# The four tiles of x on GpSimd's DMA queue instead of SyncE's

## The edit

The four loads of x are taken out of SyncE's queue and issued by GpSimd, right after its first memset. The order of the other loads in SyncE's queue is unchanged, as is every wait.

```
@@ block.sync
-            def load_x(t):
-                sp.dma_start(xs[:, t, :], x[t]).then_inc(x_loaded[t], 16)
-
             load_wv0(0)
             load_wo0(1)
             load_wv0(1)
             load_wv(1)
             load_wo(1)
-            load_x(0)
             load_wo(2)
             load_wv(2)
-            load_x(1)
-            load_x(2)
             load_wo(3)
             load_wv(3)
-            load_x(3)
             for e in range(C):
                 sp.dma_start(wq_raw[:, e, :], wq_t[e]).then_inc(wq_loaded[e], 16)
@@ block.gpsimd
             pool.memset(ones[:], 1.0).then_inc(ones_ready, 1)
+            for t in range(TT):
+                pool.dma_start(xs[:, t, :], x[t]).then_inc(x_loaded[t], 16)
             pool.memset(ident[:], 0.0).then_inc(ident_ready, 1)
```

## What the kernel has to compute

```
x = x + cross_attention(LN(x), ctx, ctx)       # Wq, Wk, Wv, Wo: 512 x 512; ctx: 8192 x 512
x = x + linear_attention(LN(x))
x = x + experts_and_convolution(LN(x))
```

## Where the time went without the edit

| | |
|---|---|
| time, median of 3 runs | 529.69 us (529.39 to 529.84) |
| the profiled execution: time, span | 529.33 us, 527.2 us |
| TensorE matmul busy | 522.1 us, 99% of the span |
| TensorE weight loads busy | 434.0 us, 82% |
| VectorE, ScalarE, GpSimd busy | 371.5, 241.4, 244.0 us |
| chain of waits that ended last | TensorE 98%, VectorE 1%, issue 1% |
| HBM | 54.55 MB read, 2.10 MB written, 107 GB/s over the span |
| queues with transfers | q1 (SyncE) 56.53 MB, q10 (ScalarE) 0.13 MB |

### One profiled run, no edit

How to read it: one execution, slowest core, us unless ns; L and a number is a source line. 1 busy time by engine, 2 the same in 40 slices (tenths; PEclk the granted TensorE clock), 3 DMA queues, 4 the chain that set the end, 5 groups by cost and what they waited for, 6 DMA issues and landing times.

```text
span 527.2 us, 6971 instructions
## 1 busy us (share of the span) xinstructions
PE 522.1 (99%) x2524; PEld 434.0 (82%) x2524; DVE 371.5 (70%) x620; ACT 241.4 (46%) x387; POOL 244.0 (46%) x159
## 2 busy tenths in 40 slices
PE   9999999999999999999999999999999999999997
PEld 8888888888888888888888888888888888888885
DVE  5573768866668776566878544999967368539897
ACT  5743434745445454454545444656555332541210
POOL 3725006331211312233144342348439939897992
PEclk9999999999999999999999999999999999999999
DMA  8821223332422233422322212243340404741102
GB/s 297 323 72 49 80 96 104 116 124 81 159 81 80 81 113 129 151 89 80 130 111 80 81 46 76 80 161 98 104 158 1 139 22 141 251 150 60 60 1 80
DMA packets 17607, 57.10 MB, mean 108 GB/s; under 512 B 2083, under 2 KB 2595, under 8 KB 16806
## 3 DMA queue, kind: packets, MB, share of 16 engines
q1 hardware_dynamic: 17430, 56.53, 30.2%
q10 hardware_dynamic: 144, 0.13, 0.1%
HBM read 54.55 MB, written 2.10 MB: 107 GB/s over the span
## 4 chain that ended last, share of the span: by engine, by line
PE 98%; DVE 1%; issue 1%; POOL 0%; DVEq 0%; POOLq 0%
PE bank L1450 26%; PE bank L1568 11%; PE bank L1579 11%; PE bank L1569 11%; PE bank L1580 11%; PE bank L1570 11%; PE bank L1581 11%; PE bank L1500 2%; PE bank L1440 1%; PE bank L1709 1%; PE bank L1461 1%; PE bank L1475 0%; DVE xs L1389 0%; PE bank L1698 0%; PE bank L1761 0%
## 5 line engine op out<-in xcount | busy, mean ns | idle before, releaser
L574 POOL TENSOR_TENSOR cn_l<-raw_n,cn_h 128x1024 fp32r<-128x1024 f32 x32 | 77.7, 2428 | 185.5 <-ACT cn_h L756 185.5
L774 ACT COPY ring<-bank 128x512 f32<-128x512 f32 x64 | 37.7, 589 | 148.4 <-PE bank L1570 148.1
L1086 DVE TENSOR_TENSOR top<-top,bank 128x512 f32<-128x512 f32 x60 | 41.1, 685 | 86.4 <-ACT ring L774 86.4
L1568 PE MATMUL bank<-qk_h,ct_h 128*128 128x512 f32 x256 | 99.8, 390 | 0.0
L1570 PE MATMUL bank<-qk_h,ct_l 128*128 128x512 f32 x256 | 99.6, 389 | 0.0
L1569 PE MATMUL bank<-qk_l,ct_h 128*128 128x512 f32 x256 | 99.6, 389 | 0.0
L1579 PE MATMUL bank<-ph,cn_h 128*128 128x512 f32 x256 | 99.6, 389 | 0.0
L1580 PE MATMUL bank<-pl,cn_h 128*128 128x512 f32 x256 | 99.6, 389 | 0.0
L1581 PE MATMUL bank<-ph,cn_l 128*128 128x512 f32 x256 | 99.6, 389 | 0.0
L1568 PEld LDWEIGHTS bank<-qk_h,ct_h 128*128 128x128 f32 x256 | 48.1, 188 | 10.7 <-issue 0.8
L1570 PEld LDWEIGHTS bank<-qk_h,ct_l 128*128 128x128 f32 x256 | 48.1, 188 | 10.1
(11 more groups left out here) (248 smaller groups left out, 904.8 us busy)
## 6 DMA issues: line engine op xcount, KB each, us to landing
raw_t<-ctx_t SPq DMA_DIRECT2D x32, 512.0 KB, 4.2
raw_n<-ctx_n SPq DMA_DIRECT2D x32, 512.0 KB, 3.3
piece_raw<-pieces SPq DMA_DIRECT2D x12, 512.0 KB, 3.3
shifted<-xn_rows SPq DMA_DIRECT2D x12, 256.0 KB, 3.2
taps<-taps_in SPq DMA_DIRECT2D x1, 1280.0 KB, 7.3
xs<-x SPq DMA_DIRECT2D x4, 256.0 KB, 5.2
wq_raw<-wq_t SPq DMA_DIRECT2D x4, 256.0 KB, 6.3
wk_raw<-wk_in SPq DMA_DIRECT2D x1, 1024.0 KB, 8.0
```

Source lines behind the costliest of these rows:

```text
L574: pool.tensor_tensor(cn[p % CNB][1][:], raw_n[p % 2][:], cn[p % CNB][0][:].bitcast(F32), ALU.subtract).then_inc(cnl_ready, 1)
L1086: dve.tensor_tensor(top[:], top[:], bank[:, S_BANKS[i % 2], :], ALU.max).then_inc(max_done, 1)
L1568: pe.matmul(bank[:, dst, :], ct[i // 2 % 2][0][:, c, keys], qk[0][:, c, :], start=(c == 0), stop=False)
```

## Expected

TensorE was taken to set the time in the first 18 us. A stall of 1.8 - 0.7 = 1.1 us plus at most 0.1 us for later blocks gave 529.7 + 1.2 = 530.9 us, range 529.5 to 532.5.

## On the chip

Slower: a run takes 0.67% more time than it did.

The kernel after took 533.18 us (median of 4, 532.23 to 533.91) beside 529.54 us before (4 runs). The ratio is 1.0067, 95% interval 1.0055 to 1.0079: 3.6 us slower. The forecast was 530.9 us with 532.5 us as its upper end: the direction held, the size did not.

A forecast was written before the change was run, and what follows sets the result against it.

The forecast's parts named there:

- x earlier can buy nothing: First 18 us: x's transposes stand behind weight products that already keep TensorE full, so earlier x gains 0 us.
- x begins to move near 3.5 us: DMA queues at the start: GpSimd issues x from about 0.8 us, and its first tile begins to move near 3.5 us.
- x and the weights then share the engines about evenly: DMA engines, from x's first movement until wo's second block lands: x and the weights each get about half.
- 0.4 to 0.8 MB ahead of the block: 1.2 to 2.4 us later, likeliest 1.8: Landing of wo's second block: 0.4 to 0.8 MB of x goes ahead, delaying it 1.2 to 2.4 us, likeliest 1.8.
- The slack of 0.7 us for that block's high part: Between ScalarE's cast of wo's second block and TensorE's first product with it at 8.09 us: 0.7 us of slack.
- the later blocks add 0.1 us at most: Later weight blocks: up to 1.9 us late, but TensorE has already moved back, so at most 0.1 us more.
- The case for no loss: Start: x overtakes under 0.25 MB before 6.8 us, 0.8 us delay stays within slack, 529.7 us; within 0.2% had chance 0.42.
- GpSimd's own issue work costs nothing: GpSimd at the start: issuing x's four loads costs 0 us, as it is idle to 8.13 us.

## Looking back

### Why the direction was right and the size wrong

The main cause of the 3.6 us (533.18 against 529.54 us) is that x's 1.05 MB took transfer time from the weights that TensorE was about to need. From 3 to 9 us x moved 1.02 MB on GpSimd's queue, beside 0.96 MB on SyncE's queue, which alone had moved 1.92 MB before, and `wo`'s block 1 was there at 10.04 us instead of by 6.78 us. That x's bytes ahead of the weights do this, whoever sends them, is shown by four runs. With all of x issued by SyncE ahead of `wv`'s block 1, and nothing on GpSimd, the kernel took 533.21 us. With two tiles early it took 531.96 us by GpSimd and 531.45 us by ScalarE. With only the first 64 of 512 columns on GpSimd's queue it took 529.72 us. Neither GpSimd's queue nor its issuing is needed for the loss. But the traces point to a share of the queue in how late the block is in the kernel after, as the second point below says.

The Trainium skill, "DMA: Bandwidth & Descriptors", section "Queues, rings and completion order", says that each DMA engine takes turns between the queues that have work for it. By that rule two busy queues share the engines; the trace agrees, with 1.02 and 0.96 MB in those six microseconds.

Point by point:

- That x earlier can buy nothing held. TensorE had no hole to fill before: its only wait of the first 30 us was 0.9 us at the very start, which is unchanged.
- That x begins to move near 3.5 us and that x and the weights then share the engines about evenly held: the first of x moved at 3.3 us, though GpSimd began to issue at 1.28 and not at 0.8 us. The step that failed is what was made of it: "0.4 to 0.8 MB ahead of the block: 1.2 to 2.4 us later, likeliest 1.8". Measured were 3.3 us. As a count of bytes it was good: x had moved 0.55 MB when the block used to land, and 0.76 MB when all weights up to the block had moved, which was 2.2 us later than before (7.9 against 5.7 us). But a transfer is there when the last of its 16 parts is, and I had no term for that. The middle part of `wo`'s block 1 came 1.7 us later than before (7.7 against 6.0 us), the last 3.3 us later (10.02 against 6.75 us). From middle to last part it was 0.7 us before; in the three kernels with nothing moving on GpSimd's queue at that time (all of x early by SyncE, two tiles by ScalarE, x issued by GpSimd only at 7.29 us) 0.8 to 1.0 us; and in the four with it 1.4 to 2.4 us, 1.7 with only an eighth of the bytes. So about half of the delay is all parts coming later by x's bytes, and the other half a few parts that trail while GpSimd's queue is at work. Why these trail is open; that all of x had gone ahead of them would fit, as all of x at 328 GB/s is 3.2 us, but is not shown.
- The slack of 0.7 us for that block's high part held. 3.3 less 0.7 is 2.6 us, and TensorE's first product with the block came 2.7 us later (8.09 to 10.81 us). It was paid in two waits, 1.24 us for `wv`'s second half block and 0.95 us for `wo`'s block 1, and the rest in smaller pieces.
- That the later blocks add 0.1 us at most failed too, and this is the second term: the queries start 4.2 us later (18.13 to 22.32 us), not 2.7. I looked for slack on TensorE only. The in-order work of VectorE and ScalarE (low parts, statistics, normalized tiles) was nearly as tight: before, the last normalized tile was done at 17.03 us and transposed at 17.23 us. That chain moved by the full 3.3 us, and then by 1.0 us more, because VectorE's low part of `wv`'s block 2 began 0.13 us after GpSimd's low part of `wo`'s block 3 and took 1.70 instead of 0.68 us. 3.3 + 1.0 = 4.3 us, which is the growth of the span between the two profiled executions (527.2 to 531.5 us); their times differ by 4.0 us, and the medians by 3.6.
- With one more wait that keeps these two operations apart, VectorE's took 0.68 us again and the queries began 0.6 us earlier, and the kernel took 532.43 us. It was 0.6 and not 1.0 us because VectorE's low part of `wo`'s block 1 now met GpSimd's cast and took 1.03 instead of 0.69 us. In all seven traced kernels that kept x in time, the start of the queries follows within 0.2 us from the start of that low part and from what such meetings added to VectorE's operations. In time alone the gain of the wait, 0.75 us between the medians, is inside the overlap of the intervals.
- The case for no loss had x overtake under 0.25 MB and the delay of 0.8 us stay within the slack, though the slack was 0.7 us. It did not arise: x moved 0.55 MB by 6.8 us, not under 0.25.
- That "GpSimd's own issue work costs nothing" held: it issued for 2.35 us, and its first split waited for a transfer until 10.73 us.

The Trainium skill, "SBUF — State Buffer", section "SBUF: two separate sides", says that VectorE and GpSimd share a pair of ports by an exclusive lock, and that an operation of VectorE with two inputs in SBUF is held off by a GpSimd operation that reads SBUF. The trace agrees: 14.00 + 1.70 = 15.70 us is where GpSimd's operation ended (15.16 us) plus 0.54 us, most of VectorE's own 0.68 us.

Left open: why single parts of a transfer trail. The second half of `wv`'s block 0 landed at 7.26 us instead of 4.94 us in the same way as `wo`'s block 1: 13 of its 16 parts were in by 5.70 us, and the last two came at 7.24 and 7.26 us. With an eighth of the bytes on GpSimd's queue the last part of `wv`'s block 1 came 1.7 us behind the other fifteen, and the low part of `wo`'s block 1 began 1.2 us later, a third of the full delay. There the queries began 1.1 us later, though the time hardly moved (ratio 1.0008, 0.9999 to 1.0017).

### What to carry to other kernels

Where the DMA engines are full, the order within one queue is a schedule, and a second queue breaks it: a transfer that nobody needs yet takes its share from those that are waited for. Size the delay by all of the early bytes, not by those that fit before the old landing: that gave 1.6 us where 1.6 and 1.8 were measured (half of x early) and 3.2 where 3.3 and 3.4 were (all of x). It is a rule of thumb: on GpSimd's queue a part of the delay was single parts that trailed, and with an eighth of x it was 1.2 us against 0.4. And a chain on other engines that has no wait on TensorE's list can still be 0.2 us short of one: look up how long before its use each input is done.

### What was not expected of the hardware

A second queue does not always get its half of the engines at once. With x issued by GpSimd only at 7.29 us, its queue moved nothing until 11.02 us, 3.7 us later, while SyncE's queue moved 1.44 MB; with x issued at 1.28 us it was 2.1 us. Why, is open; the trace does not show when the transfers were there to be taken. The first tile of 256 KB landed 6.4 us after its issue (5.2 us in the median before), the root for tile 0 held up ScalarE's next weight cast, TensorE waited 4.86 us, and the kernel took 536.76 us. Here x could come neither early nor late for nothing.

After long waits TensorE's granted clock fell. The stretch from 16 to 20 us of that kernel:

```profile
16.00:20.00 4.00, 4.00 (x13) 3.13 (x12) 3.30 (x12) 1.98 (x5) 0.09 (x1) 0.50 1.02 405
```

0.50 is the lower of the two levels, 1.2 GHz, behind the wait of 4.86 us. Behind a wait of 2.67 us (all of x early on SyncE) the mean was 0.79 and 0.78 in the two stretches from 8 to 16 us, and behind one of 2.39 us (two tiles on GpSimd) 0.61 from 8 to 12 us. Behind one of 2.44 us (the kernel after with one wait more) it stayed at 1.00, so the length of the wait alone does not decide. With waits of 1.24 and 0.95 us, in the kernel after, it stayed at 1.00 too, so there the clock is no part of the loss.

The pace of TensorE's first products differs between executions: the 256-column matmuls start 0.21 us apart up to 6.4 us before and after, but 0.12 us apart from 4.8 us at the latest in four of the experiments. Where they are quicker, TensorE only waits longer for the same landing: 2.44 instead of 1.24 us in the kernel after with one wait more, with the next product at 8.15 against 8.20 us. The length of a wait is thus no measure of a delay; the start of the work behind it is.
